# Second expert layer scatters with addition into the output, GpSimd pauses during the last layer norm, and all norms run by halves

## What was changed

- Each routed tile of the second expert layer is scattered with addition straight into the output in DRAM. Each scatter waits for the one before it. ScalarE first stores `h` to the output, and GpSimd adds the shared expert's rows by one DRAM-to-DRAM transfer (`add_shared`), placed just before it splits the last expert. The load back, the additions on VectorE and the last store are gone.
- GpSimd splits five experts, waits until norm 3 and its rows are done, splits a sixth, sorts, and splits three more.
- Norms 1, 2 and 3 run by halves; TensorE's transposes, its warm-up products and the order of the query and key products follow the halves.
- Ten tiles of the second expert layer instead of eight run before the loop.

```diff
+SPLIT_NORM = 5
-SPLIT_ATTN = 7
+SPLIT_ATTN = 6
-        self.start = self.first + (3 if shared else 4)
+        self.start = self.first + (5 if shared else 4)
...
-            out_project(1, range(DC))
-            warm(3, 10)
+            out_project(1, range(DC))
...
-            transposes(xn, 1)
+            transposes(xn, 1, (0,))
+            warm(7, 6)
+            transposes(xn, 1, (1,))
...
-            warm(7, 16)
-            transposes(xn, 2)
+            warm(7, 8)
+            transposes(xn, 2, (0,))
             pe.wait_ge(sem("ld_attn"), 112)
-            for n in range(4 * HA):
-                m, hf = n // 2, n % 2
-                if n < 2:
-                    pe.wait_ge(sem("ln_xnT"), 5 + n)
+            for n, (m, hf) in enumerate(qk_order):
+                if n == 2:
+                    transposes(xn, 2, (1,))
+                if n in (0, 2):
+                    pe.wait_ge(sem("ln_xnT"), 5 + n // 2)
...
-                        if c == CH - 1 and isinstance(n, int) and 2 <= n < lay.first + 2 and lay.first:
+                        if c == 1 and isinstance(n, int) and 2 <= n < lay.first + 2 and lay.first:
                             store(n - 2, par)
...
+            act.wait_ge(sem("h_new"), 4 * NT)
+            act.dma_start(out.rearrange("(n p) c -> p n c", p=TP), h[:]).then_inc(sem("stored"), 16)
...
             def place(L, n, par):
 
                 pool.wait_ge(sem(f"o_done{L}"), n + 1)
...
+                if n == L1.first:
+                    pool.wait_ge(sem("shared_added"), 16)
+                else:
+                    pool.wait_ge(sem(f"placed1_{1 - par}"), 16 * ((n - L1.first + 1) // 2))
+                PV.indirect_dma_start(out=out, out_offset=to, in_=tl[L].ot[:, par, :], in_offset=None,
+                                      bounds_check=T - 1, oob_is_err=False,
+                                      compute_op=ALU.add).then_inc(sem(f"placed{L}_{par}"), 16)
+
+            def add_shared():
+
+                pool.wait_ge(sem("stored"), 16)
+                for k in range(2):
+                    pool.wait_ge(sem(f"od_{k}"), 16 * ((L1.first + 1 - k) // 2))
+                pool.dma_start(out, made_d[0:T], accum_op=ALU.add, max_dma_last_dim=24 * D).then_inc(sem("shared_added"), 16)
...
-            for e in range(early):
+            for e in range(SPLIT_NORM):
                 split(1, e)
-            for e in range(early, SPLIT_ATTN):
+            pool.wait_ge(sem("rows"), 2)
+            for e in range(SPLIT_NORM, SPLIT_ATTN):
                 split(1, e)
             pool.wait_ge(sem("row_twice"), 16)
             pool.wait_ge(sem("tagged"), 1)
             sort(1)
             for e in range(SPLIT_ATTN, L1.experts):
+                if e == L1.experts - 1:
+                    add_shared()
                 split(1, e)
...
-            def norm_by_halves(L, update):
+            def norm(L, update, between=None):
...
-            def norm(L, update):
-                for i in range(NT + 2):
...
-                elif (n, c) == (L1.tiles - 3, 2):
-                    dve.wait_ge(sem("ld_shared"), 16)
-                    link(V.tensor_tensor(h[:], h[:], shared, ALU.add))
...
             experts(1, behind)
-            for n in range(2):
-                dve.wait_ge(sem(f"back1_{n}"), 32)
-                part = slice(n * (NT // 2), (n + 1) * (NT // 2))
-                for k in range(2):
-                    last = V.tensor_tensor(h[:, part, :], tl[1].back[k][:, part, :], h[:, part, :], ALU.add)
...
```

More of the change, by code:

```diff
@@ L272, in build @@
         made_d = nc.dram_tensor("made", (L1.first * SLOTS, D), F32, kind="Internal").ap()
-        by_token = [nc.dram_tensor(f"by_token{n}", (LAYERS[n].top * T + LAYERS[n].routed * SLOTS, D), F32,
-                                   kind="Internal").ap() for n in range(2)]
+        by_token = nc.dram_tensor("by_token", (L0.top * T + L0.routed * SLOTS, D), F32, kind="Internal").ap()
         per_half = DC * NQ
@@ L283, in build @@
         x_banks = [6, 7, 4, 5, 2, 3]
+        qk_order = [(0, 0), (1, 0), (0, 1), (1, 1)] + [(m, hf) for m in range(2, 2 * HA) for hf in range(2)]
         def half(ap, n):
@@ L296, in mo_bank @@
                 return ps[0:TP, 6 + i // 2, i % 2 * 256:i % 2 * 256 + D]
-            return ps[0:TP, i - NT // 2, 0:D]
+            return ps[0:TP, i - 1, 0:D]
         def whole_of(L, e):
@@ L412, in _ @@
             load_experts(1, range(LATE, L1.experts))
-            for k in range(2):
-                sp.wait_ge(sem(f"od_{k}"), 16 * ((L1.first + 1 - k) // 2))
-            sp.dma_start(shared, made_d[0:T].rearrange("(n p) c -> p n c", p=TP)).then_inc(sem("ld_shared"), 16)
+            sp.wait_ge(sem("stored"), 16)
+            sp.wait_ge(sem("shared_added"), 16)
             for par in range(2):
                 sp.wait_ge(sem(f"placed1_{par}"), 16 * (L1.routed // 2))
-            for n in range(2):
[L420 to L427, removed]
         @block.tensor
@@ L1109, in experts @@
                         act.dma_start(t.back[0][:, n * (NT // 2):(n + 1) * (NT // 2), :],
-                                      by_token[0][n * TH:(n + 1) * TH].rearrange("(n p) c -> p n c", p=TP)).then_inc(
+                                      by_token[n * TH:(n + 1) * TH].rearrange("(n p) c -> p n c", p=TP)).then_inc(
                             sem(f"back0_{n}"), 16)
@@ L1131, in _ @@
             for aa in range(HA):
-                act.wait_ge(sem("qk_done"), 2 * (aa + 1))
+                act.wait_ge(sem("qk_done"), max(qk_order.index((aa, 0)), qk_order.index((aa, 1))) + 1)
                 for j in range(HG):
@@ L1234, in place @@
                 pool.wait_ge(sem(f"o_done{L}"), n + 1)
-                PV.indirect_dma_start(out=by_token[L], out_offset=bass.IndirectOffsetOnAxis(
-                    ap=tag_to[:, par:par + 1], axis=0), in_=tl[L].ot[:, par, :],
-                    in_offset=None).then_inc(sem(f"placed{L}_{par}"), 16)
+                to = bass.IndirectOffsetOnAxis(ap=tag_to[:, par:par + 1], axis=0)
+                if L == 0:
+                    PV.indirect_dma_start(out=by_token, out_offset=to, in_=tl[L].ot[:, par, :],
+                                          in_offset=None).then_inc(sem(f"placed{L}_{par}"), 16)
+                    return
+                if n == L1.first:
[10 more added lines that the diff above has]
+                pool.dma_start(out, made_d[0:T], accum_op=ALU.add, max_dma_last_dim=24 * D).then_inc(sem("shared_added"), 16)
             pool.wait_ge(sem("tok_mm"), NT)
@@ L1339, in norm_by_halves @@
                     last.then_inc(sem("ln_var"), 1)
+                    if between and n == 0:
+                        between()
                     dve.wait_ge(sem("ln_rstd"), 2 * L + n + 1)
@@ L1342, in norm_by_halves @@
                         normalise(L, i)
-            def norm(L, update):
-                for i in range(NT + 2):
[L1347 to L1363, removed]
+            norm(0, rms)
             dve.wait_ge(sem("pads_clear"), 1)
@@ L1470, in add_state_space @@
             def add_state_space(i):
-                if i == NT // 2:
-                    skip_and_gate(2 * DC - 1)
                 dve.wait_ge(sem("mo_mm"), i + 1)
@@ L1636, in _ @@
             link(V.tensor_scalar(steps_half[:], numbers[:, 1:1 + E], float(HALF), None, ALU.mult))
-            norm(1, add_state_space)
+            norm(1, add_state_space, lambda: skip_and_gate(2 * DC - 1))
             rows(0)
@@ L1751, in _ @@
             for k in range(2):
-                V.tensor_copy(tag[k][:, :, 0], places[:, k])
+                V.tensor_copy(tag[k][:, :, 0], places[:, 0])
                 last = V.tensor_tensor(tag[k][:, :, 1], rs[:, k], rs[:, 3], ALU.mult)
@@ L1761, in behind @@
                     tile_experts(1)
-                elif (n, c) == (L1.tiles - 3, 2):
-                    dve.wait_ge(sem("ld_shared"), 16)
-                    link(V.tensor_tensor(h[:], h[:], shared, ALU.add))
             experts(1, behind)
-            for n in range(2):
-                dve.wait_ge(sem(f"back1_{n}"), 32)
-                part = slice(n * (NT // 2), (n + 1) * (NT // 2))
-                for k in range(2):
-                    last = V.tensor_tensor(h[:, part, :], tl[1].back[k][:, part, :], h[:, part, :], ALU.add)
-                    if k == 0:
-                        link(last)
-                last.then_inc(sem("h_final"), NT // 2)
 def kernel(**inputs):
```

## What the kernel has to compute

```python
h = tok(x)                               # patches, projection, rms norm
h = h + state_space(layernorm(h))
h = h + experts_top1(layernorm(h))       # 8 experts, hidden 512
h = h + attention(layernorm(h))
h = h + experts_top2(layernorm(h))       # below
...
scores = sqrt(softplus(flat @ gate_w))
_, indices = top_k(scores + gate_bias, 2)
weights = scores[indices] / sum
y = _expert(flat, w1s, w2s, w3s)         # shared expert, hidden 768
out = y + sum over the two chosen experts of weight * _expert(flat, w1[e], w2[e], w3[e])
```

## Baseline

| what | value |
|---|---|
| time, median of 3 runs (lowest, highest) | 494.27 us (493.99, 494.77) |
| time of the profiled execution | 492.53 us |
| its span in the trace | 490.6 us |
| TensorE busy | 382.6 us, 78% |
| VectorE busy | 368.9 us, 75% |
| GpSimd busy | 250.6 us, 51% |
| ScalarE busy | 206.3 us, 42% |
| share of the last chain on VectorE / TensorE | 26% / 15% |

### Its profile

The page is one execution under the profiler, slowest core; times in us unless marked ns, Lnnn a source line. Parts: engine busy times, 40 slices in busy tenths (PEclk is TensorE's granted clock), DMA queues, the critical chain, the costliest instruction groups (busy, mean ns, idle before and its releaser), DMA issues.

```text
span 490.6 us, 8319 instructions
## 1 busy us (share of the span) xinstructions
PE 382.6 (78%) x2669; PEld 259.7 (53%) x2690; DVE 368.9 (75%) x818; ACT 206.3 (42%) x476; POOL 250.6 (51%) x183
## 2 busy tenths in 40 slices
PE   3999577667687854799489898749999899999970
PEld 3876354434364654355278343529566566666640
DVE  1376989999999780457353679997999999988872
ACT  1785766337531020355327023213455455555430
POOL 0049499999999104012317989990579411111210
PEclk9999779999999975999879999966999999999995
DMA  8986702221000001111186976624753211111004
GB/s 255 284 294 191 250 0 62 75 101 43 23 21 0 1 0 50 44 49 34 33 219 253 392 257 235 217 65 120 280 176 104 76 39 38 38 38 38 18 17 116
DMA packets 25138, 55.75 MB, mean 114 GB/s; under 512 B 4608, under 2 KB 13792, under 8 KB 24736
## 3 DMA queue, kind: packets, MB, share of 16 engines
q1 hardware_dynamic: 15152, 43.31, 26.6%
q10 hardware_dynamic: 7840, 7.59, 5.8%
q0 software_dynamic: 2112, 4.41, 2.7%
HBM read 49.04 MB, written 9.50 MB: 119 GB/s over the span
## 4 chain that ended last, share of the span: by engine, by line
DVE 26%; PE 15%; issue 6%; DMA 2%; ACT 1%; DVEq 0%; SPq 0%; ACTq 0%; POOL 0%; POOLq 0%
PE ps L433 14%; DVE big L1544 4%; DVE ps L1538 4%; DVE big L1534 3%; DVE big L1698 2%; DVE big L1546 2%; DVE xn L1323 2%; DVE big L1691 1%; DMA big<-by_token 1%; DMA by_token<-big,tag_to 1%; PE ps L682 1%; DVE big L1509 1%; DVE tags L1525 1%; DVE big L1679 0%; DVE big L1482 0%
## 5 line engine op out<-in xcount | busy, mean ns | idle before, releaser
L433 PE MATMUL ps<-big 128*128 (+11 forms) x1477 | 241.7, 323 | 62.7 <-DVE big L1438 23.0
L433 PEld LDWEIGHTS ps<-big 128*128 128x128 bf16 (+4 forms) x1497 | 135.2, 115 | 137.4 <-issue 44.9
L1235 POOL DMA_INDIRECT by_token<-big,tag_to x24 | 24.0, 1001 | 120.7 <-DVE big L1509 78.1
L1199 POOL TENSOR_TENSOR big<-big 128x1536 bf16<-128x1536 f32 (+3 forms) x34 | 71.3, 2097 | 22.4 <-DMA big<-in_ex 13.2
L1438 DVE TENSOR_TENSOR_SCAN big<-big,ps 128x576 f32<-128x576 f32 x48 | 64.9, 1352 | 4.6 <-ACT big L1000 0.4
L1265 POOL TENSOR_TENSOR big<-big 128x1152 f32<-128x1152 f32 x23 | 60.3, 2622 | 1.8 <-DVE big L1438 0.4
L433 PE MATMUL ps<-big,ident 128*128 128x288 f32 x192 | 57.6, 428 | 1.2 <-DVE big L1468 1.2
L1000 ACT ACTIVATE big<-big,negA 128x280 f32<-128x280 f32 x96 | 42.3, 518 | 29.5 <-DVE big L1438 27.6
L1087 ACT ACTIVATE ps<-ps 128x256 f32<-128x256 f32 x63 | 23.2, 368 | 63.9 <-PE ps L433 55.6
L1056 ACT ACTIVATE big<-ps 128x512 bf16<-128x512 bf16 x79 | 47.1, 596 | 5.5 <-PE ps L682 5.4
L1208 POOL TENSOR_TENSOR big<-land 64x768 bf16<-64x768 f32 (+1 forms) x34 | 42.9, 1263 | 2.8
(11 more groups left out here) (167 smaller groups left out, 427.0 us busy)
## 6 DMA issues: line engine op xcount, KB each, us to landing
big<-in_ex SPq DMA_DIRECT2D x9, 768.0 KB, 4.9
land<-in_ex SPq DMA_DIRECT2D x18, 384.0 KB, 3.8
big<-in_ex SPq DMA_DIRECT2D x9, 576.0 KB, 5.9
big<-in_ex SPq DMA_DIRECT2D x8, 512.0 KB, 4.7
land<-in_ex SPq DMA_DIRECT2D x16, 256.0 KB, 2.8
big<-in_ex SPq DMA_DIRECT2D x8, 384.0 KB, 5.7
sorted<-in_blank SPq DMA_DIRECT2D x1, 2709.0 KB, 12.9
big<-sorted ACTq DMA_DIRECT2D x19, 129.0 KB
```

The lines of the kernel that those rows point to most:

```text
L433: return nc.tensor.matmul(o_, l, r, start=start, stop=stop)
L1199: link(PV.tensor_tensor(wpair[L][:, e, lo:hi, 0], wf32[L][:, e, lo:hi], wpair[L][:, e, lo:hi, 1], ALU.subtract))
```

## Timing with the edit

Change in run time: +1.0%.

The changed kernel took 499.62 us (median of 4 executions, 497.30 to 501.49), the kernel before 494.52 us: a ratio of 1.0103, interval 1.0065 to 1.0140. It is slower by about 5 us where 3.5 us less were forecast, and lies above the range. The executions of the changed kernel lie up to 4 us apart, those of the kernel before up to 6 us in the later comparisons (491.65 to 497.70 us), and each trace shows one of them: 499.89 us with a span of 498.0 us after, 492.53 us with 490.6 us before. So traces are read here for what each stage takes, and medians for what it is worth. Times are medians over executions in the chip's fast state; the one slow execution, 501.81 us of the kernel with added warm-up products, would make that kernel's median 498.43 us and not 497.84 us. In lines of the changed kernel, or of an experiment, L counts the lines of that kernel.

What follows compares the result with a forecast made beforehand. The prediction took VectorE and TensorE in turn as the bound and summed -8 + 4 - 0.8 + 6.5 - 4.5 - 0.7 = -3.5 us, to 490.8 us, range 485.5 to 496.0.

Steps and rivals of the forecast that it cites:

- halves in norms 1 and 2: Norms 1 and 2 run by halves: perhaps 0.8 us gained, since norm 2's wait for the attention weights stays.
- The gain of norm 3: Norm 3 with GpSimd paused and run by halves: normalising and cast get faster, returning about 8 us.
- the sixth split: Routing after norm 3: GpSimd's sixth split beside it holds up small one-source operations, costing 4 us.
- The stall: Before the third routed tile's tags: VectorE waits some 6.5 us for the first scatter, behind three splits and the shared rows' addition.
- The end: Kernel's end: load back, additions and store go, last scatters wait in turn at about 4.7 us each; 4.5 us gained.
- The rival of 6.5 us for each and 502 us in all: Routed tiles: summing scatters outlast the tile period of about 6 us, sixteen end at 498 us; slower given 0.23.
- The removed addition of the shared rows: Second expert layer: the shared rows' addition is removed, gaining some 0.7 us.

## Afterwards

### Why the prediction was wrong

**The outcome.** The forecast was 3.5 us less, to 490.8 us; the kernel got 5.1 us slower, 499.62 us against 494.52 us, a ratio of 1.0103 (1.0065 to 1.0140). Two losses outweigh the saved end. VectorE's stretch from the routing to the third routed tile's tags grew by 8.1 us, mainly because GpSimd now splits a third expert and adds the shared rows ahead of its first scatter: with the last split left out the kernel took 493.41 us, some 6 us less, and without the shared rows 495.15 us. And the stage of query and key products grew by 6.1 us (25.2 to 31.3 us by the traces) because norm 2 was rearranged: with norm 2 alone put back the kernel took 495.33 us, 4.0 us less than the changed kernel beside it. Only the first of these was in the forecast.

**Norm 2: the step that failed.** The prediction took halves in norms 1 and 2 to give perhaps 0.8 us, "since in norm 2 the wait for the attention weights stays". The wait was seen, not what it does to TensorE: in place of a gain of 0.8 us the stage of query and key products lost 6.1 us, and these 6.9 us are most of the 11.1 us between the forecast and the sum of the measured terms below. Before, 16 warm-up products and both halves' transposes kept it busy until 0.33 us before the first product, and the granted clock of the following 8 us was 1.00, 2.4 GHz. With 8 products and half the transposes it idled 2.87 us, and the clock in the same 8 us was 0.53, mostly 1.2 GHz: a product took 0.52 us and not 0.25 us. The Trainium skill, TensorE: Matmul & The Clock Gate, section "Part 1: The HAM clock gate", says that "the default state is throttled, and activity releases the throttle"; the trace agrees, with 0.53 after the idle stretch and 1.00 after the busy one. The order by halves adds a second gap, since the second half's transposes stand between the products: with eight more warm-up products in the first gap and the clock at 1.00, the stage took 27.4 us in the trace. By the traces, then, some 4 to 5 us go with the clock (31.3 and 32.7 us less 27.4) and 2.2 us with the order (27.4 less 25.2). The medians don't confirm this division: that filled kernel took 497.84 us, only 1.5 us below the changed kernel, and its executions lie from 493.94 to 500.53 us. So how the loss divides in other executions isn't settled.

**Norm 3 and routing: a term too small.** The gain of norm 3 was forecast at 8 us and measured 6.8 us from its first addition to the first routing instruction (17.8 to 11.0 us; 12.3 us in a second trace): GpSimd's pause took the normalising from 8.62 to 1.90 us and the cast from 2.02 to 0.76 us, as argued, while the halves wait twice for ScalarE, 0.60 us each. But the sixth split, moved beside the routing, was priced at 4 us and cost 6.8 us (11.1 to 17.9 us; 16.2 us in the second trace), so next to nothing was left. The prediction let only operations with one source be held up; operations with two sources were held as well, 1.08 us in place of 0.20 us. The Trainium skill, SBUF — State Buffer, section "SBUF: two separate sides", says that GpSimd and VectorE share one port pair as an exclusive lock, and counts VectorE's operations with two SBUF inputs among those that need it, against a GpSimd operation that reads SBUF; the trace agrees with that 1.08 us, whose operation ended at 340.90 us, 0.06 us after GpSimd's own beside it. With six experts split before the norm and none between it and the sort, the routing took 11.7 us and the kernel 496.98 us. The mechanism was right in the main, the size was not.

**The stall: right.** VectorE's wait for the first scatter was forecast at 6.5 us and took 5.57 us. The stretch from the routing to the third tags grew by 8.1 us, since tag copies held up by splits took 1.2 us more and two waits for ScalarE, which the forecast lacked, 1.3 us. The reason given, three splits and the addition ahead of the first scatter, held: without the split the stretch grew by 2.4 us, without the addition by 2.9 us. What the prediction did not name is that GpSimd idles 4.48 us for the last shared tile's store before it issues the addition.

**The end: right, in part by luck.** A gain of 4.5 us was forecast, 4.9 us measured (13.3 to 8.4 us). The last two scatters start 4.61 us apart, against the 4.7 us assumed for each. But no line of the trace before has that price: from 475.50 us to the end of the last transfer at 480.37 (478.02 and 2.35) are 4.87 us for two scatters that overlap, and a plain transfer alone took 2.35 us. The rival of 6.5 us for each and 502 us in all did not come, and the tiles kept their pace of about 6 us. The removed addition of the shared rows was put at 0.7 us; the stretch from the third tags to the last tile fell by 0.6 us, in a second trace by 0.3 us.

**The sum with the measured terms.** By the first trace: -6.8 + 6.8 + 6.1 + 8.1 - 4.9 - 0.6 = +8.7 us, less 0.9 us in the attention and 0.2 us ahead of norm 2, so +7.6 us, where the spans differ by 7.4 us. The medians differ by 5 us. The traced execution of the kernel before took 492.53 us, less than its median of 494.52 us.

### What to carry to other kernels

When a stage is started earlier by doing half of its input, look at what the engine does until its other inputs land: the earlier start bought nothing here, because the products waited for the weights all the same (first product at 254.35 us, 254.69 us before), and TensorE came out of the idle stretch at the lower clock. GpSimd's work, moved from beside one stage of VectorE, holds up the stage that it is moved to; here 10 us of free room lay just ahead of the norm (312 to 322 us), and the split was moved behind it. A queue that runs in order delays its first urgent item by everything placed ahead of it, so price that queue up to the first item that somebody waits for.

### What the runs showed of the hardware

- A scatter of 128 rows of 192 float32 that adds into DRAM took GpSimd 1.55 us in the mean (24.8 us for 16) and 3.8 us to land at the end of the kernel; plain scatters of the same shape took 1.00 us in the mean (24.0 us for 24) and 2.35 us at the end. Where each waited only for the one before it, they started 3.87 to 4.61 us apart in the changed kernel's trace.
- The granted clock fell to the lower level after 2.87 and 3.61 us in which TensorE waited for a transfer, behind only 8 warm-up products and one half's transposes: the 8 us from 254 us had 0.53 and 0.50 in these two traces, against 1.00 where the engine had been kept busy. In three more kernels with the same norm 2 it was 0.73, 0.50 and 0.50, with waits of 4.36, 2.68 and 3.45 us; in the second of these the clock had not risen ahead of the wait (0.50 from 246 to 264 us).
- Operations of VectorE on 96x48 float32 took 0.18 to 0.20 us alone and up to 2.77 us beside GpSimd's split; each of those held up ended within 0.1 us after a GpSimd operation did (336.13 us behind 336.09 us for the longest).
